# Expert weights prepared in linear attention, the state product by halves, and a tail interleaved anew

## What was changed

- The high parts of the expert weights are copied by ScalarE in linear attention instead of in FFN0, and the low parts are subtracted by GpSimd after that, instead of by VectorE in FFN0. The raw weights lie in `gb`, free until the routing weights arrive. The high part of the attention weights is copied by VectorE instead of ScalarE.
- Five cleared products in linear attention give way to the first half of the state product.
- In the tail the steps are interleaved anew; the first gate and up products come ahead of the last value products; the last copy of the values and the weightings of the first part are VectorE's.
- Cleared products are added behind the product of the scales, ahead of the first transposes, and ahead of the last transposes.
- The last two down products of the first expert stage come behind the maxima of step 19.

```diff
@@ -69,7 +69,7 @@
 PVS = 3
 
 
-DONE = (0,) * 8 + (2, 5, 8, 10, 10, 11, 13, 14, 15, 16, 17, NC * NU)
+DONE = (0,) * 8 + (2, 5, 8, 10, 10, 11, 13, 14, 15, 16, 17, 18)
 UPDATED = DONE.index(NU)
 
 
@@ -166,6 +166,8 @@
             held.append(n)
             n += 1
             if n in (firsts[0], len(EXPS)):
+                if n == len(EXPS):
+                    out += [("gate", 0, 0), ("up", 0, 0)]
                 while held:
                     out.append(("pv", tuple(held[:PVS])))
                     held = held[PVS:]
@@ -175,14 +177,14 @@
                 held = held[PVS:]
 
     L = 2 * MOE1 + 1
-    out += [("gate", 0, 0), ("yout", 1), ("up", 0, 0), ("gate", 0, 1), ("final", 1), ("silu", 0, 0), ("up", 0, 1), ("project", 1)]
-    out += [("moments", L), ("silu", 0, 1), ("gated", 0, 0), ("hm", 0, 0), ("gate", 0, 2), ("up", 0, 2), ("norm", L)]
-    out += [("silu", 0, 2), ("gated", 0, 1), ("hm", 0, 1), ("ln", L), ("gate", 1, 0), ("route", 3), ("gated", 0, 2)]
-    out += [("hm", 0, 2), ("up", 1, 0), ("silu", 1, 0), ("weigh", 3), ("gate", 1, 1), ("up", 1, 1), ("turn", 0, 0)]
-    out += [("put", 0, 0), ("gated", 1, 0), ("hm", 1, 0), ("silu", 1, 1), ("gate", 1, 2), ("turn", 0, 1), ("put", 0, 1)]
-    out += [("gated", 1, 1), ("up", 1, 2), ("silu", 1, 2), ("hm", 1, 1), ("turn", 0, 2), ("put", 0, 2), ("turn", 1, 0)]
-    out += [("put", 1, 0), ("down", 0, 0), ("down", 0, 1), ("down", 0, 2), ("gated", 1, 2), ("hm", 1, 2), ("update", 0)]
-    out += [("turn", 1, 1), ("put", 1, 1), ("turn", 1, 2), ("put", 1, 2), ("down", 1, 0), ("down", 1, 1), ("down", 1, 2)]
+    out += [("silu", 0, 0), ("gate", 0, 1), ("silu", 0, 1), ("yout", 1), ("up", 0, 1), ("gated", 0, 0), ("gate", 0, 2), ("final", 1)]
+    out += [("up", 0, 2), ("project", 1), ("moments", L), ("silu", 0, 2), ("hm", 0, 0), ("gated", 0, 1), ("turn", 0, 0), ("put", 0, 0)]
+    out += [("norm", L), ("hm", 0, 1), ("ln", L), ("turn", 0, 1), ("gate", 1, 0), ("gated", 0, 2), ("hm", 0, 2), ("up", 1, 0)]
+    out += [("put", 0, 1), ("silu", 1, 0), ("route", 3), ("down", 0, 0), ("gate", 1, 1), ("up", 1, 1), ("gated", 1, 0), ("weigh", 3)]
+    out += [("turn", 0, 2), ("put", 0, 2), ("silu", 1, 1), ("hm", 1, 0), ("down", 0, 1), ("gate", 1, 2), ("up", 1, 2)]
+    out += [("gated", 1, 1), ("hm", 1, 1), ("turn", 1, 0), ("put", 1, 0), ("silu", 1, 2), ("down", 0, 2), ("turn", 1, 1)]
+    out += [("gated", 1, 2), ("hm", 1, 2), ("update", 0), ("put", 1, 1), ("down", 1, 0), ("turn", 1, 2), ("put", 1, 2)]
+    out += [("down", 1, 1), ("down", 1, 2)]
     return moe, out + [("update", 1)]
 
 
@@ -315,8 +317,9 @@
 
 
         pool1 = sb("pool1", [P, max(SU * CW, 5 * S + TB)])
-        raw_g, raw_u = pool1[:, 0:NU * P], pool1[:, NU * P:2 * NU * P]
-        o = 2 * NU * P
+        gflat = gb[:, :, :].rearrange("p r n -> p (r n)")
+        raw_g, raw_u = gflat[:, 0:NU * P], gflat[:, NU * P:2 * NU * P]
+        o = 0
         raw_a = pool1[:, o:o + W_END]; o += W_END
         raw_q = pool1[:, o:o + 2 * F].bitcast(I32).rearrange("p (a n) -> p a n", a=2); o += 2 * F
         assert o <= max(SU * CW, 5 * S + TB)
@@ -578,8 +581,6 @@
             def step(s):
                 if s[0] == "moments":
                     rstd(s[1])
-                if s[0] == "hm" and s[1] == 0:
-                    weighted_part(pool, s)
             pool.memset(still[:, :], 0.0).then_inc(still_ready, 1)
             link(pool.memset(warm[:, :], 0.0))
             pool.memset(rows[:, :], 0.0).then_inc(rows_clear, 1)
@@ -613,7 +614,6 @@
             taps()
 
             pool.wait_ge(wl_ready, 1)
-            pool.wait_ge(prep, 2)
             pool.wait_ge(w2_ready, 1)
             pool.memset(vx[:, :, D:D + 1], 1.0).then_inc(ones_ready, 1)
             rstd(3)
@@ -626,6 +626,9 @@
             for at, of in ((twice, 0), (twice, 2), (once, 1)):
                 ins = pool.tensor_copy(at[:, :, of * HD:(of + 1) * HD], slots(ident))
             ins.then_inc(consts, 1)
+            for at, (low, raw, high) in enumerate(((gl, raw_g, gh), (vl, raw_u, vh))):
+                pool.wait_ge(hi_ready, 2 + at)
+                pool.tensor_tensor(low[:, :], raw, high[:, :].bitcast(F32), ALU.subtract).then_inc(prep, 1)
             rstd(4)
             rstd(5)
             pool.memset(stq[:, :, :].bitcast(F32), 0.0).then_inc(stg_clear, 1)
@@ -633,7 +636,7 @@
             rstd(7)
 
             for n in range(NC * NU):
-                for m in units_done(n + 1) if n < NC * NU - 1 else ():
+                for m in units_done(n + 1) if n < NC * NU - 1 else range(DONE[n], NC * NU):
                     if m < NC * NU - 1:
                         weighted(pool, m)
                 for s in MOE_STEPS[n]:
@@ -696,14 +699,6 @@
                     if n == (3 if p == FFN0 else 2):
                         ln(2 * p + 1)
                         residual(2 * p + 1)
-                    if p == FFN0 and n == 1:
-                        act.wait_ge(a_loaded, 16)
-                        act.activation(wh[:, :], raw_a, ACT.Copy).then_inc(hi_ready, 1)
-                    if p == FFN0 and n == 3:
-                        act.wait_ge(g_loaded, 32)
-                        act.activation(gh[:, :], raw_g, ACT.Copy).then_inc(hi_ready, 1)
-                    if p == FFN0 and n == 5:
-                        act.activation(vh[:, :], raw_u, ACT.Copy).then_inc(hi_ready, 1)
                 if p == FFN0:
 
                     act.activation(warm[:, :], warm[:, :], ACT.Exp)
@@ -734,7 +729,6 @@
             def linear():
 
                 act.wait_ge(wl_ready, 1)
-                act.wait_ge(prep, 2)
                 act.wait_ge(w2_ready, 1)
                 q_features(0)
                 kv_features(0)
@@ -746,6 +740,9 @@
                 spread(1)
 
                 act.activation(warm[:, :], warm[:, :], ACT.Silu)
+                act.wait_ge(g_loaded, 32)
+                act.activation(gh[:, :], raw_g, ACT.Copy).then_inc(hi_ready, 1)
+                act.activation(vh[:, :], raw_u, ACT.Copy).then_inc(hi_ready, 1)
                 for t in range(4):
                     act.wait_ge(yt_full, t + 1)
                     act.activation(mix[:, t * 2 * P:(t + 1) * 2 * P], bank[TURNS[t]][:, 0:2 * P], ACT.Identity,
@@ -804,13 +801,11 @@
                     if n == 0:
                         act.wait_ge(hm_ready, NC * NU - 1)
                     act.activation(pb[:, n % PB, :], bank_of(s), ACT.Exp, scale=SCALE).then_inc(p_ready, 1)
-                if s[0] == "yraw":
-                    act.wait_ge(pv_done, len(EXPS) if s[1] else PV_A)
-                    if s[1]:
-                        act.wait_ge(yo_full, 1)
-                    act.activation(ysb[:, :], bank[VALUES[s[1]]], ACT.Copy).then_inc(ysb_ready, 1)
-                    if s[1]:
-                        act.activation(warm[:, :], warm[:, :], ACT.Silu)
+                if s[0] == "yraw" and s[1] == 0:
+                    act.wait_ge(pv_done, PV_A)
+                    act.activation(ysb[:, :], bank[VALUES[0]], ACT.Copy).then_inc(ysb_ready, 1)
+                if s[0] == "yraw" and s[1]:
+                    act.activation(warm[:, :], warm[:, :], ACT.Silu)
                 if s[0] == "silu":
                     m, _, w = part(s)
                     silu(m, w)
@@ -912,14 +907,8 @@
             def ffn(p):
                 L = 2 * p
                 split(L + 1)
-                if p == FFN0:
-                    dve.wait_ge(hi_ready, 2)
-                    dve.tensor_tensor(gl[:, :], raw_g, gh[:, :].bitcast(F32), ALU.subtract).then_inc(prep, 1)
                 update(L, 0.25)
                 moments(L + 2)
-                if p == FFN0:
-                    dve.wait_ge(hi_ready, 3)
-                    dve.tensor_tensor(vl[:, :], raw_u, vh[:, :].bitcast(F32), ALU.subtract).then_inc(prep, 1)
                 norm(L + 2)
                 split(L + 2)
                 update(L + 1, 0.25)
@@ -1099,6 +1088,10 @@
                     dve.scalar_tensor_tensor(out=q[:, heads, M_LO], in0=m, scalar=-1.0,
                                              in1=q[:, heads, M_HI].bitcast(F32), op0=ALU.mult, op1=ALU.subtract)\
                         .then_inc(neg_ready, 1)
+                if s[0] == "yraw" and s[1]:
+                    dve.wait_ge(pv_done, len(EXPS))
+                    dve.wait_ge(yo_full, 1)
+                    dve.tensor_copy(ysb[:, :], bank[VALUES[1]]).then_inc(ysb_ready, 1)
                 if s[0] == "yout":
                     dve.wait_ge(yo_full, s[1] + 1)
                     v = bank_of(s).rearrange("p (h n) -> p h n", h=H)
@@ -1114,7 +1107,7 @@
                 if s[0] == "gated":
                     m, _, w = part(s)
                     gated(m, w)
-                if s[0] == "hm" and s[1]:
+                if s[0] == "hm":
                     weighted_part(dve, s)
                 if s[0] == "update":
                     update(2 * MOE1 + s[1], 0.5)
@@ -1134,6 +1127,8 @@
```

(26 more changed lines are left out.)

## The program it belongs to

```python
x = x + 0.5 * L0_ffn(layernorm(x))    # dequantized weights, silu(y @ w1 + b1) @ w2 + b2, own layernorm and residual
x = x + L0_attn(layernorm(x))         # linear attention (elu + 1 features) + 3-tap convolution, then @ Wp.T
x = x + 0.5 * L0_ffn(layernorm(x))
x = x + 0.5 * L1_ffn(layernorm(x))    # experts
x = x + L1_attn(layernorm(x))         # causal attention, 16 heads of 8, rotary
x = x + 0.5 * L1_ffn(layernorm(x))

def L1_ffn(x):                        # 16 experts of width 64, top 2, and one shared of 256
    probs = softmax(x @ router_w.T)
    top_w, top_i = top_k(probs, 2)
    top_w = top_w / top_w.sum(-1)
    dense_w = zeros(T, 16).at[rows, top_i].add(top_w)
    out = sum over e of dense_w[:, e, None] * ((silu(x @ Wg[e]) * (x @ Wu[e])) @ Wd[e])
    return out + sigmoid(x @ shared_gate_w) * ((silu(x @ Sg) * (x @ Su)) @ Sd)
```

## Baseline

| | |
|---|---|
| time, median of 3 runs | 220.94 us (219.46 to 221.28) |
| the profiled execution | 221.75 us, its span 220.0 us (slowest core; the others 212.6 to 217.5) |
| granted TensorE clock, mean of that core | 0.953 |
| TensorE busy | 197.7 us (90%) |
| VectorE busy | 125.2 us (57%) |
| ScalarE busy | 101.1 us (46%) |
| GpSimd busy | 64.7 us (29%) |

### Profiler output for the unedited kernel

The page is one execution under the profiler, slowest core; times in us unless marked ns, Lnnn a source line. Parts: engine busy times, 40 slices in busy tenths (PEclk is TensorE's granted clock), DMA queues, the critical chain, the costliest instruction groups (busy, mean ns, idle before and its releaser), DMA issues.

```text
span 220.0 us, 4175 instructions; the slowest of 8 cores (212.6 to 220.0 us)
## 1 busy us (share of the span) xinstructions
PE 197.7 (90%) x1485; PEld 155.6 (71%) x1485; DVE 125.2 (57%) x408; ACT 101.1 (46%) x190; POOL 64.7 (29%) x100
## 2 busy tenths in 40 slices
PE   8799798899998999999979999599997989994995
PEld 2467676785687887689769988488775666563785
DVE  0562776356545967211685569686569996315541
ACT  2089844811882245112221562354775647663141
POOL 3476446003862200688372422020000001004200
PEclk9769999999999699999999999969999999999599
DMA  4299200000000006949930000000000000000000
GB/s 114 94 285 351 89 1 1 1 3 0 0 3 0 0 8 175 213 98 191 213 76 0 0 3 0 1 0 3 4 0 0 3 0 4 3 0 0 3 0 24
DMA packets 4829, 10.82 MB, mean 49 GB/s; under 512 B 549, under 2 KB 935, under 8 KB 4682
## 3 DMA queue, kind: packets, MB, share of 16 engines
q1 hardware_dynamic: 4660, 10.55, 18.8%
q10 hardware_dynamic: 150, 0.01, 0.1%
HBM read 10.36 MB, written 0.20 MB: 48 GB/s over the span
## 4 chain that ended last, share of the span: by engine, by line
PE 33%; DVE 9%; issue 5%; ACT 2%; POOL 1%; POOLq 0%; ACTq 0%; DVEq 0%
PE bank L1489 4%; PE bank L1479 4%; PE bank L1416 4%; PE bank L1370 3%; PE bank L1396 2%; DVE masked L1086 2%; PE bank L1183 2%; PE bank L1472 2%; DVE hn L880 2%; PE bank L1187 2%; PE bank L1184 2%; PE bank L1175 1%; PE bank L1179 1%; PE bank L1176 1%; PE bank L1389 1%
## 5 line engine op out<-in xcount | busy, mean ns | idle before, releaser
L437 POOL TENSOR_TENSOR hbuf<-pool,gb 128x512 f32<-128x512 f32 x19 | 23.9, 1280 | 30.7 <-DMA gb<-cw_rows 16.0
L558 POOL TENSOR_SCALAR rtmp<-mv 128x4 f32<-128x4 f32 (+1 forms) x12 | 4.7, 389 | 83.3 <-DVE mv L870 83.0
L1036 DVE TENSOR_TENSOR pool<-sg,bank 128x512 f32<-128x512 f32 (+1 forms) x26 | 17.0, 662 | 20.5 <-PE bank L1179 14.8
L806 ACT ACTIVATE pool<-bank 128x512 f32<-128x512 f32 x36 | 20.5, 599 | 10.3 <-PE bank L1492 5.8
L769 ACT ACTIVATE sg<-bank 128x512 f32<-128x512 f32 (+1 forms) x26 | 14.9, 581 | 22.2 <-PE bank L1179 20.4
L1370 PE MATMUL bank<-dw,hbuf 128*128 128x128 f32 x160 | 20.5, 277 | 2.8 <-POOL hbuf L437 1.7
L1370 PEld LDWEIGHTS bank<-dw,hbuf 128*128 128x128 f32 x160 | 19.7, 191 | 4.6 <-issue 1.6
L1086 DVE CUSTOM_DVE_ANT_0 masked<-bank,consts_f 128x512 bf16<-128x512 f32 x32 | 21.2, 683 | 2.7 <-PE bank L1479 2.7
L880 DVE TENSOR_SCALAR hn<-x,mv,rs 128x128 f32<-128x128 f32 x40 | 14.8, 455 | 8.9 <-POOL rs L559 5.1
L1489 PE MATMUL bank<-qz,kt 128*128 128x512 f32 (+3 forms) x48 | 16.7, 404 | 1.9 <-DVE mx L1086 1.4
L1479 PE MATMUL bank<-kt,qz 128*128 128x512 f32 x48 | 16.8, 427 | 0.3
(11 more groups left out here) (211 smaller groups left out, 442.1 us busy)
## 6 DMA issues: line engine op xcount, KB each, us to landing
gb<-cw_rows SPq DMA_DIRECT2D x8, 512.0 KB, 8.3
tables<-table_in SPq DMA_DIRECT2D x1, 1024.0 KB, 12.2
gb<-cw_rows SPq DMA_DIRECT2D x4, 256.0 KB, 11.0
pool<-gw_in SPq DMA_DIRECT2D x1, 640.0 KB, 7.5
pool<-uw_in SPq DMA_DIRECT2D x1, 640.0 KB, 9.7
dw<-dw_in SPq DMA_DIRECT2D x1, 640.0 KB, 10.3
x<-x_in SPq DMA_DIRECT2D x2, 256.0 KB, 6.1
pool<-q_in SPq DMA_DIRECT2D x2, 256.0 KB, 6.3
```

Of the source, the lines that this page charges most:

```text
L437: eng.tensor_tensor(hbuf[:, m % HB, :], su[:, su_of(m), :], gb[:, m % GB, :], ALU.mult)\
L806: act.activation(pb[:, n % PB, :], bank_of(s), ACT.Exp, scale=SCALE).then_inc(p_ready, 1)
L1036: dve.tensor_tensor(su[:, su_of(m), 0:w], sg[:, m % 2, 0:w], up_bank(m)[:, 0:w], ALU.mult)\
```

## On the chip

Change in run time: -3.1%.

| | before | after |
|---|---|---|
| median | 221.28 us (5 runs) | 213.93 us (5 runs) |
| ratio | | 0.9691, 95% interval 0.9639 to 0.9744 |
| spans of the 8 cores in the profiled run | 212.6 to 220.0 us | 207.7 to 213.2 us |
| median of the 8 spans | 216.4 us | 209.5 us |

The account below looks back on a forecast made before the run. TensorE, busy for 90% of the span, was taken as the bound, so waits and low clock counted. Savings of 1.8 + 1.0 + 0.7 + 0.8 + 2.5 = 6.8 us led from 220.94 to 214.1; predicted 214.2 us, range 211.0 to 217.8.

Parts of the forecast that it names:

- Second subtraction: First feed-forward stage: the subtraction no longer shares its time with GpSimd's small operation (1.38 us), saving 1.0 us.
- Copies and first subtraction: First feed-forward stage, first product to x update: moving ScalarE's three preparing copies and VectorE's first subtraction saves 1.8 us.
- Cleared products at the start: Ahead of the first feed-forward stage: they should keep the clock up (0.50 from 10 to 13 us), saving 0.7 us.
- Linear attention: State product by halves saves nothing; moved copies and subtractions fall in a gap ending with the moments at 52.7: 0.
- the way to a slower kernel: Stretched GpSimd subtractions, clock drops where cleared products were removed, VectorE's queue holding up the tail: 222 us; slower chance 0.04.
- End of the first expert stage: TensorE waits 1.07 us for the last weighting; maxima now fill the wait, saving 0.8 us.
- Tail: Work in the gaps and four cleared products restore most of 2.8 us of clock, normalization shortens, VectorE carries weightings: 2.5 us.
- The fear that VectorE's queue would hold up the tail: In the tail, part of the strongest way to the other side, 222 us; chance of slower by over 1% 0.04.

## Review

### Why the prediction was right in its sum and wrong in several terms

The forecast was 214.2 us, the median is 213.93 us. The main cause of the gain is the tail (the last expert stage): with the old tail alone put back the kernel took 217.44 us, 3.5 us of the 7.35. Of the tail's gain most is clock: its first stretch took 15.3 us on most cores before, at a granted clock of 0.78, and 11.9 us at full clock on 21 of 32 cores with the new tail, while at equal full clock it went from 12.9 (one core) to 11.9. The second cause is the order at the end of the first expert stage: with that alone undone the kernel took 216.87 us, and the stretch from the first to the second update of that stage 37.43 instead of 35.48 us. The third is that the expert weights are no longer prepared in the first feed-forward stage: 1.14 us between its two updates, back in full when the preparation was. One by one:

- **Second subtraction (of the low parts of the expert weights, out of the first feed-forward stage), 1.0 us forecast: right.** It measured 1.14 us (7.55 to 6.41 us). With the preparation put back, VectorE's subtraction of 128x1280 (1.46 us) and GpSimd's small operation (1.38 us) started 0.17 us apart and ended 0.09 us apart; alone the latter took 0.23 us. This is what the Trainium skill states in "SBUF — State Buffer", section "SBUF: two separate sides": a VectorE operation with two SBUF inputs and a GpSimd operation that reads SBUF exclude one another for a whole instruction. The trace agrees.
- **Copies and first subtraction, 1.8 us forecast: too large.** The step took the slowest core's 9.99 us and the second feed-forward stage's 8.03 us and gave the whole difference, 1.96 us less some rest, to the preparation. From first product to first update it is 9.28 us now on every core and 10.04 us at the median core with the preparation back: 0.76 us. The other 1.25 us of the difference to the later stage stay with the preparation gone, so they are not its. Three cores before took 11.1 to 11.8 us there, so for them more was saved, but these were cores that began this stretch early (at 9.2 to 9.3 us), and not the slowest one.
- **Cleared products at the start, 0.7 us forecast: right for cores with late x, a loss on the others.** These are products whose result nobody reads, put in to keep TensorE busy. The clock fell on 2 of 8 cores before and on 7 of 8 with these products taken out of the changed kernel, and on 3 of 48 cores in all kernels that have them. But the step looked only at a core with late x (first statistics at 6.70 us). There they bring 0.5 to 1.1 us, by the two such cores of the kernel without them. On cores with x near 4 us they delay the first transposes to 8.5 to 9.6 us, and from first statistics to first update those took 15.0 to 16.6 us with them and 14.9 to 15.1 us without. Together with the step above the forecast had 2.5 us. At the median core the first update came at 20.20 us instead of 20.27, and over 40 cores that start as the changed kernel does at 20.09: 0.1 to 0.2 us. On the slowest core of each profile, both with late x, it came at 21.09 instead of 22.73 us: 1.6 us.
- **Linear attention, 0 forecast: right at the median, and a cost missed.** The halves of the state product saved nothing (20.34 and 20.33 us), and the subtractions on GpSimd, 2.92 and 2.90 us, ended 3.21 us before the next moments. But 12 of 48 cores took 1.6 us more there, at a lower clock, and none of 16 with the product whole and the five cleared products kept, which makes the halves and the missing products the likely cause; it is not shown, as the kernels with only the order of the down products or only the preparation put back have the halves and had none of 16 either. The time is that of the slowest core, so this counts, by how much was not measured alone; the slowest core of the profile after was one of the twelve (22.0 us). That the clock drops there was named only as part of the way to a slower kernel.
- **End of the first expert stage, 0.8 us forecast: mis-sized, 1.94 us measured.** The step counted TensorE's wait of 1.07 us. What bound the stretch was VectorE: it waited 1.84 us, with its weighting done, for the products of the maxima that stood behind TensorE's wait and the down product. That wait is gone, and it came back with the old order, at 1.84 us. A second effect was not forecast at all: with the old order the clock fell at the start of the causal attention on 6 of 8 cores before and on 4 of 8 when only this order was put back, with the new one on none of 48, which is 0.32 us at the median core (36.77 to 36.45 us).
- **Tail, 2.5 us forecast: mis-sized, 3.68 us measured** in its two stretches (15.30 to 12.55, 2.89 to 1.96), of which 0.27 us are given back in the stretch ahead. The fear that VectorE's queue would hold up the tail was the wrong way round. With the new order and GpSimd's weightings the first stretch took 15.58 us, no less than the old tail's 15.03: with the new order all of that gain hangs on the weightings on VectorE. GpSimd's queue puts the first one behind the moments, where it takes 1.04 us instead of 0.68 beside a normalization of 1.06 instead of 0.34 us. That is 1.3 us at like clock; the rest is the clock, at most 0.88 over the stretch on all 8 cores. The Trainium skill says in "GPSIMD Engine Reference", section "4.1 Engine selection", to give elementwise work on a tile to VectorE; the trace agrees, by 1.04 to 0.68 us. The four cleared products are 0.6 us of it against the profile after (13.16 us without them), 1.3 us against the 11.9 that the median of 32 cores with them shows; they act by the clock, since at full clock the stretch took 11.85 us without them. The 0.93 us of the second stretch belong to the new order: they stay, at 1.95 us, without the cleared products and with GpSimd's weightings.

That the sum came out was luck: terms that were too large and too small cancelled. At the median core, where the spans went down by 6.9 us, the two terms of the first stage up to its first update were too large by 2.4 us together (2.5 against 0.07 in the profile). Against that, the second subtraction brought 0.14 us more than forecast, the end of the expert stage 1.14 us more, the clock behind it 0.32 us that had no term, and the tail 0.91 us more (3.68 less the 0.27 given back, against 2.5). On the slowest cores of the two profiles the first stage did bring 1.6 us up to the first update, and linear attention took 1.7 us of it again.

Open: the old order with the weightings on VectorE was not tried, so how much of the tail's gain needs both is not known. Nor was the changed kernel with only the state product whole again, nor the copy of the attention weights by VectorE or the last copy of the values by VectorE, each by itself.

### What to carry to other kernels

Look for the engine that idles behind a wait, not only at the wait: TensorE's 1.07 us hid VectorE's 1.84 us. Moving a short operation to a second engine pays only if that engine's queue reaches it in time, and if the two do not then run side by side from the same memory; here the faster place for all of it was one engine. Read a stage on all cores before filling a gap with cleared work: on cores without the gap the filler is a delay, and work pulled out of a busy place may open a gap in which the clock falls on only a quarter of the cores, yet the slowest core is the time.

### What was not expected of the hardware

- With the same program, the same stretch takes one of two times on different cores of one run: 20.33 or about 22.0 us in linear attention, 11.9 or about 13.3 us in the tail. They go with a granted clock of 1.00 and of less (0.59 in the window of the slower core in linear attention, 0.87 over the tail's stretch). Within each group the cores agree within 0.15 us.
- The first statistics of x, which wait for its load, begin between 3.5 and 7.3 us, from core to core and run to run. About half of this spread goes into the first update: over 40 cores that start alike, those with the first statistics before 5 us (median 4.2) had it at 19.9 us, those from 6 us on (median 6.7) at 21.2 us. So it reaches the slowest core.
